# VectorE's order in a stencil half: layer-norm's last step moved behind the product with c_xm, the sum of edges behind Ym

### What does this kernel compute?

```python
Af, Bf = A_grid[None] * f[:, None], B_grid[None] * f[:, None]
df = -(grad(Af[:, 0], 1) + grad(Af[:, 1], 2)) \
     + 0.5 * (grad2(Bf[:, 0], 1) + grad2(Bf[:, 1], 2) + grad(grad(Bf[:, 2], 2), 1) + grad(grad(Bf[:, 2], 1), 2))
x = maximum(f + df * dt[:, None, None], 0)            # one-sided differences on the borders

h = gelu(x @ down_W.T + down_b)                       # 512 -> 128
h = h @ expert_W[idx].T + expert_b[idx] + domain_emb[idx]   # one of 16 experts for each image
y = h @ up_W.T + up_b + x                             # 128 -> 512, residual
out = (y - mean(y)) * rsqrt(var(y) + 1e-5) * gamma + beta
```

### What does the change do?

In `row_terms` three things change place on VectorE; no instruction is added or removed. Ym goes ahead of the sum of edges (`edge_columns`). The product with c_xm comes right behind that sum. `finish` of an older pair, which stood ahead of Ym, now stands between the product with c_xm and V. The first image's halves (`first_terms`) are as before.

```diff
                 dve.tensor_tensor(out=U[:, h, :, :], in0=u_ps[:, :, :], in1=c_xp[:, :, J], op=ALU.mult).then_inc(s["xp_done"], 1)
+                dve.tensor_tensor(out=Ym[:, h, :, 1:H], in0=u_ps[:, :, 0:H - 1], in1=c_ym[:, :, H * h:H * h + H - 1], op=ALU.mult).then_inc(s["ym_done"], 1)
                 dve.wait_ge(s["de_ready"], n + 1)
                 edge_columns(h)
+
+                dve.wait_ge(s["ym_done"], n + 1)
+                dve.tensor_tensor(out=u_ps[:, :, :], in0=u_ps[:, :, :], in1=c_xm[:, :, J], op=ALU.mult).then_inc(s["xm_done"], 1)
                 q = pair_of(b, k, h, 5)
                 if q:
                     finish(*q)
-                dve.tensor_tensor(out=Ym[:, h, :, 1:H], in0=u_ps[:, :, 0:H - 1], in1=c_ym[:, :, H * h:H * h + H - 1], op=ALU.mult).then_inc(s["ym_done"], 1)
-                dve.wait_ge(s["ym_done"], n + 1)
-                dve.tensor_tensor(out=u_ps[:, :, :], in0=u_ps[:, :, :], in1=c_xm[:, :, J], op=ALU.mult).then_inc(s["xm_done"], 1)
                 dve.wait_ge(s["d_done"], n + 1)
                 dve.wait_ge(s["edge_done"], n + 1)
                 dve.wait_ge(s["xm_done"], n + 1)
                 dve.tensor_tensor(out=V[:, h, :, :], in0=u_ps[:, :, :], in1=D[:, h, :, :], op=ALU.subtract).then_inc(s["uv_done"], 1)
```

### What did one profiled run look like?

How to read it: one execution, slowest core, us unless ns; L and a number is a source line. 1 busy time by engine, 2 the same in 40 slices (tenths; PEclk the granted TensorE clock), 3 DMA queues, 4 the chain that set the end, 5 groups by cost and what they waited for, 6 DMA issues and landing times. The chain is left out here.

```text
span 635.6 us, 12357 instructions
## 1 busy us (share of the span) xinstructions
PE 592.8 (93%) x3667; PEld 440.2 (69%) x3667; DVE 595.4 (94%) x775; ACT 544.9 (86%) x1024; POOL 562.5 (89%) x493
## 2 busy tenths in 40 slices
PE   1897899999999999999999999999999999999994
PEld 0455777777777777777777777777777777777672
DVE  6998899999999999999999999999999999999965
ACT  0766989999999999999999999999999999999873
POOL 2288999999999999999999999999999999999951
PEclk9899999999999999999999999999999999999998
DMA  9968567766666677766666677666666777666452
GB/s 255 355 260 226 129 166 216 216 159 200 188 167 175 191 210 215 190 177 194 183 159 191 194 215 215 168 194 187 173 166 196 204 215 202 167 196 188 75 181 100
DMA packets 33911, 121.66 MB, mean 191 GB/s; under 512 B 3667, under 2 KB 5770, under 8 KB 29158
## 3 DMA queue, kind: packets, MB, share of 16 engines
q1 hardware_dynamic: 24208, 87.80, 36.9%
q0 software_dynamic: 9264, 33.05, 30.3%
q10 hardware_dynamic: 422, 0.60, 0.4%
HBM read 50.10 MB, written 38.31 MB: 139 GB/s over the span
## 5 line engine op out<-in xcount | busy, mean ns | idle before, releaser
L367 POOL TENSOR_TENSOR C<-f,W 128x1024 f32<-128x1024 f32 x63 | 159.1, 2525 | 4.1
L665 PE MATMUL x_ps<-wide,YmDYp 128*128 128x128 f32 x1008 | 143.0, 274 | 14.4 <-POOL YmDYp L374 11.2
L374 POOL TENSOR_TENSOR YmDYp<-u,c_yp 128x1020 f32<-128x1020 f32 (+1 forms) x63 | 149.5, 2374 | 0.0
L665 PEld LDWEIGHTS x_ps<-wide,YmDYp 128*128 128x128 f32 x1008 | 115.8, 140 | 38.0 <-POOL YmDYp L374 18.3
L697 PE MATMUL y_ps<-comb,hT 128*128 128x512 f32 x256 | 131.0, 593 | 0.8 <-ACT hT L551 0.8
L707 PE MATMUL x_ps<-xT,downT 128*128 128x512 f32 x256 | 115.2, 593 | 0.7 <-ACT xT L524 0.7
L699 PEld LDWEIGHTS y_ps<-wide,xbT 128*128 128x128 f32 x512 | 64.0, 140 | 67.4 <-issue 67.4
L438 ACT ACTIVATE u_ps<-f,dt_u 128x1024 f32<-128x1024 f32 x64 | 72.5, 1133 | 41.1 <-DVE V L938 38.4
L962 DVE SCALAR_TENSOR_TENSOR y_ps<-y_ps,neg_mean,gamma 128x512 f32<-128x512 f32 x128 | 90.2, 751 | 4.1 <-ACT spent L508 4.1
L978 DVE SCALAR_TENSOR_TENSOR g<-y_ps,rstd,beta 128x512 f32<-128x512 f32 x128 | 89.6, 742 | 2.1 <-POOL rstd L381 1.8
L508 ACT ACTIVATE spent<-y_ps,neg_mean 128x512 f32<-128x512 f32 x128 | 88.0, 709 | 0.0
(11 more groups left out here) (143 smaller groups left out, 1028.5 us busy)
## 6 DMA issues: line engine op xcount, KB each, us to landing
f<-in_x_dram SPq DMA_DIRECT2D x32, 1024.0 KB, 4.8
out_dram<-g SPq DMA_DIRECT2D x64, 512.0 KB, 3.1
U<-YmDYp POOLq DMA_DIRECT2D x63, 512.0 KB, 5.0
comb<-comb_dram SPq DMA_DIRECT2D x32, 258.0 KB, 4.8
comb_dram<-staged SPq DMA_DIRECT2D x1, 1032.0 KB, 4.5
c_c<-in_L_cond_B_grid_dram SPq DMA_DIRECT2D x1, 1024.0 KB, 4.9
c_xm<-in_L_cond_A_grid_dram SPq DMA_DIRECT2D x1, 1024.0 KB, 10.1
g<-in_L_cond_B_grid_dram SPq DMA_DIRECT2D x1, 1024.0 KB, 15.3
```

The lines of the kernel that those rows point to most:

```text
L367: pool.tensor_tensor(out=C[:, h, :, :], in0=f[:, k, :, J], in1=W[:, :, :], op=ALU.mult).then_inc(s["c_done"], 1)
L374: pool.tensor_tensor(out=Yp[:, h, :, 0:n], in0=u[:, k, :, lo:lo + n], in1=c_yp[:, :, lo:lo + n], op=ALU.mult).then_inc(s["y_done"], 1)
L665: return pe.matmul(bank[:, t_out * P:t_out * P + P], term, place, start=start, stop=stop, is_transpose=True, skip_group_check=True)
```

### How long did it take before?

| what | before |
|---|---|
| time, median of 3 runs | 637.5 us (637.01 to 637.98) |
| profiled execution: own time | 637.39 us |
| profiled execution: span | 635.6 us |
| VectorE busy | 595.4 us (94%) |
| TensorE busy (matmuls) | 592.8 us (93%) |
| GpSimd busy | 562.5 us (89%), the issuing of its DMAs not counted |
| ScalarE busy | 544.9 us (86%) |
| mean granted TensorE clock | 0.994 |

### What was expected?

The prediction took a loop through several engines as the bound: 16.6 + 2.3, about 18.95 us, 1.0 us more an image. 28 x 1.0 = 28 us on 637.5 us gave 665.5 us, between 656 and 671.

### Did it help?

Change in run time: +4.5%.

The kernel with the change takes 666.06 us (median of 4 runs, 665.84 to 666.09), against 637.56 us before: a ratio of 1.0447, with a 95% interval of 1.0429 to 1.0465. That is 28.5 us slower. The profiled execution took 665.84 us, its span 664.0 us.

The account below looks back on a forecast made before the run.

Parts of the forecast that it names:

- the first half's finish closes the loop: First half: finish frees two y_ps banks for TensorE's up projection, with 1.43 us of slack in a 17.95 us loop.
- the second half's has slack: Second half: the up projection starts about 3 us behind finish, so nothing is lost there.
- finish would end about 2.3 us later: First half: Ym and the c_xm product go ahead of finish, ending it about 2.3 us later; 1.0 us more an image.
- some 28 images pay: Steady state: some 28 of the 32 images pass through the loop, each 1.0 us longer, 28 us in all.
- The sum for the new loop: One image's loop: about 16.6 us needed, plus 2.3 us from the later finish, about 18.95 us.
- VectorE would save its short waits: VectorE, around the c_xm product and V: finish fills the short waits, saving some 0.2 us a half.
- The faster way: VectorE runs ahead, banks free in time; 0.2 us saved in some 60 halves, about 630 us; chance of faster 0.05.
- the one through hT: Loop from finish through up and down projection, hT, ScalarE's fixed order, u_ps and Z; needs about 16.6 of 17.95 us.

### Why was the prediction right: a late release of two PSUM banks closed a loop?

The main cause: in the first half of an image the change puts two products of 1.2 us ahead of the last step of the layer norm (finish). That step frees two y_ps banks for TensorE's up projection, and had 1.43 us of slack. It ends 2.29 us later, so TensorE stands idle in front of the up projection until finish ends, 38.4 us in all where it waited for finish not once. Behind it hang the down projection, hT (ScalarE's GELU of it), the rest of ScalarE's fixed order up to u_ps (the scaled field of the next image), Z (VectorE's first product on u_ps), and finish again. This loop grew from 17.95 us, slack included, to 18.98 us an image, and the kernel from 637.56 to 666.06 us.

Point by point:

- That the first half's finish closes the loop, and the second half's has slack: shown. With the new order in the second half alone the kernel took 637.75 us, with it in the first half alone 665.42 us.
- That finish would end about 2.3 us later and cost 1.0 us an image: 2.29 and 1.03 us. That only the part beyond the slack counts was shown apart: with finish put back by Ym alone, 1.13 us, the kernel took 637.71 us.
- That some 28 images pay, 28 us: the trace has 29 such waits of TensorE and 28 passes between the first and the last; 28 x 1.03 = 28.8 us, and the whole loss was 28.5 us.
- The sum for the new loop was rounded up on its way. An image of 17.95 us less 1.43 us of slack plus 2.3 us is 18.82 us, 0.87 us more an image and some 24 us in all; the prediction wrote 16.6, 18.95 and 1.0 us. The 0.16 us from 18.82 to the measured 18.98 are 0.06 us from the end of finish to the up projection and 0.1 us more in that projection's first matmuls, for which it named no term. That its 665.5 us came within 0.6 us of the measured 666.06 us is in part luck.
- That VectorE would save its short waits, some 0.2 us a half: under-sized. From the start of Z to the end of V (303.36 to 310.98) a first half took 7.62 us before and takes 7.28 us now (297.08 to 304.36), 0.34 us less; about 0.1 us of it comes from the sum of edges, which now fits into the short wait between Ym and the product with c_xm. It was worth nothing. With the loop cut, by moves on ScalarE alone, the new order took 637.64 us and the old one 637.68 us: in the first half V then waits for GpSimd's D instead, and Z to V takes 7.66 us against 7.64; in the second half it takes 7.33 us against 7.62, and the kernel is no faster for it.
- The faster way, VectorE running so far ahead that the banks are free in time, did not come: Z now waits for u_ps 1.3 us in each image.
- What the prediction did not see is that the loop has two branches. It followed the one through hT. With ScalarE's 1.24 us product W (for GpSimd's C) moved out of that branch, the kernel took 654.81 us and not the 637.56 us of before, since a second branch, through TensorE's stencil and ScalarE's second ReLU (xT), needs 18.57 us an image. Only with both cut, by writing the next u_ps ahead of that second xT too, did the loss vanish: 637.64 us, with VectorE still in the order of the change.

The Trainium skill, Perfetto Trace Analysis (Optimization Strategy), says that the same gap repeating on the engine that should be saturated can mean too few buffers for the next tile. This trace agrees: a gap of 1.31 us in front of one up projection of each image, ended by the release of two of four y_ps banks. No run here gave it more banks. The same page of the Trainium skill (Identifying the Most-Contended Engine) calls the engine with the highest occupancy the one to optimize first. By busy time that was VectorE, at 94%, and here the measurement differs: with the loop cut, VectorE was busy 589.4 us in the new order and 595.7 us in the old one, and the kernel took 637.64 us and 637.68 us. GpSimd, at 89% without the issuing of its DMAs, is the one that TensorE and VectorE wait for in the kernel with the loop cut. That GpSimd sets the 17.95 us is read from these waits; no run shortened its work.

### What carries over to other kernels?

Before an instruction is moved later in an engine's order, list who waits for it and the slack of each, and follow the waiter round: where the path comes back to the moved instruction, every microsecond beyond the slack is paid in each pass. In these runs a move within the slack cost nothing, and time saved on an engine that another one holds up brought nothing. To prove such a loop, leave the suspected order as it is and cut the loop somewhere else; where only part of the time comes back, look for a second branch between the same two points.

### What did the runs show of the hardware?

On VectorE an instruction that waits for the one right ahead of it starts behind its end. In the kernel before, the product with c_xm (start 308.38) stands right ahead of V:

```profile
309.75 1.23 DVE L938 TENSOR_TENSOR V<-u_ps,YmDYp 128x1024 f32<-128x1024 f32 x1
```

V starts 0.14 us behind the end of that product (308.38 + 1.23 = 309.61 to 309.75), and 0.14 us is also the median of the halves from 100 to 560 us. The product itself starts 0.03 us behind the end of Ym (307.14 + 1.21 = 308.35), for which it waits. With finish between product and V, V starts 0.08 us ahead of the end of finish (301.83 + 1.40 = 303.23 to 303.15). An unrelated instruction between the two thus gave back about 0.2 us.
